# Layer 0 feed-forward of a small language-model tower: centring moved into the transposition back, second norm divided anew, up projection in 64-row halves

## The chip, the cores and the metric

The kernel runs on one core of one Trainium2 chip. The metric is the device time of that core in microseconds, the median of three runs. Each core has a matrix engine (PE, with its weight loads listed apart as PEld), a vector engine (DVE), an engine for activation functions (ACT), a general-purpose engine (POOL) and a queue engine for transfers (SP). Each works through its own queue in order, and they meet through semaphores.

## What is computed

64 sequences of 200 tokens go through a tower: token and position embedding with a norm, two layers of a frequency filter with a feed-forward each, one attention stage, and one stage of eight experts with the best two taken for each token. The part that matters here is the feed-forward with its two norms in each of the two layers:

```python
x = _ln(x, ln0_w, ln0_b)
for l in range(L):
    f = jnp.fft.rfft(x, axis=1, norm='ortho')
    ...
    x = _ln(y + x, fln_w[l], fln_b[l])
    h = jax.nn.gelu(jnp.einsum('bsh,hf->bsf', x, d1_w[l]) + d1_b[l], approximate=False)
    h = jnp.einsum('bsf,fh->bsh', h, d2_w[l]) + d2_b[l]
    x = _ln(h + x, iln_w[l], iln_b[l])
```

HID is 64 and DFF is 256. The norm subtracts the mean over the 64 values of a token and divides by the root of their variance.

## The kernel before

Tokens lie on 100 partitions (half a sequence), so that 64 sequences make 128 tiles of 100 tokens by 64 values, held in `X` (input and output of a layer) and `Z` (after the filter). The filter is a convolution along the tokens: for each of the 64 values two float32 matmuls of 100 weight columns and 128 moving columns (lines 466 and 467), four values to a step, each step stored to `Z` by DVE (line 476).

The feed-forward works on groups of `GT` = 8 tiles; there are 16 groups, and 400 columns (`NC`) to a group once tokens are turned onto the free axis, two tiles stacked on the 128 partitions. In layer 0 all 16 groups run in a stage of their own. In layer 1 the same code runs two groups (`AHEAD`), and the other 14 run inside the attention stage in code of their own (names with `x_`), which the change doesn't touch. A group goes through these steps:

- first norm: DVE sums `Z` (`f_SUM`, line 515) and centres it (`f_CEN`, 517), ACT squares (`f_SQ`, 578), DVE sums the squares (`f_SS`, 523), POOL adds epsilon and takes the power -0.5 (`f_RS`, 602 and 604), DVE scales (`f_XN`, 529);
- transposition in: four transposes on PE into `f_PT` (623), and ACT applies the norm's weight and bias on the way out to `f_XT` (584);
- up projection: four float32 matmuls of 400 columns into four PSUM tiles `f_PH` (633). Weights `D1Z` have 128 rows of which 64 are zeros, so that each matmul takes one of the two stacked tiles. A float32 matmul shows as two instructions. ACT takes Gelu of each (`f_G`, 593);
- down projection: four matmuls in column halves into `f_PY` (642), and DVE adds bias and residual (`f_R`, 538);
- transposition back: four transposes on PE into `f_PR` (651);
- second norm: sum (515) and centring (517) by DVE, read from PSUM, square by ACT (578), sum of squares by DVE (523), epsilon and power by POOL (602, 604), and in layer 0 the product into `X` by POOL (609); in layer 1 three DVE products and sums with the last weights (550, 553, 556).

The order on each engine is written by hand, by `pipelined(eng, count, unroll, stages)`: in step n it runs each stage of its list in turn, for group n minus the stage's lag. The same list says what runs ahead of what. In layer 0, PE has transposition in at lag 1, down at 2, transposition back at 3, up at 1. DVE has scale in 1, centre in 0, residual 3, squares in 0, squares out 4, centre out 3. ACT has square in 0, affine 1, Gelu 1, square out 3. POOL has rstd in 0, rstd out 4, scale out 4. Tiles between engines are double, and waits named `late` and `first` guard their reuse. Each layer's stage ends with all engines, and the next convolution begins only then. Constants (`EYE`, weights) are set up at the start, beside the gather of the embeddings by POOL.

Of the kernel before, what the change touches and what calls it, by code (L numbers as in the profile page):

```python
# [15 lines left out]
HID = 64  # L16
# [67 lines left out]
def build(nc, x, emb, pos, ln0_w, ln0_b, cw, fln_w, fln_b, d1_w, d1_b, d2_w, d2_b, iln_w, iln_b,  # L84
# [16 lines left out]
    with ctx:  # L101

        X = sb(ctx, "X", [P, TILES, HID])
        EYE = sb(ctx, "EYE", [P, P])
        NHALF = sb(ctx, "NHALF", [P, GT])
        EPS_T, EPS_L = sb(ctx, "EPS_T", [P, GT]), sb(ctx, "EPS_L", [P, GT])
        D1Z = sb(ctx, "D1Z", [P, LAYERS, 2, DFF])
        D2 = sb(ctx, "D2", [P, LAYERS, 2, HID])
# [37 lines left out]
        with ExitStack() as st:  # L146
# [187 lines left out]
            def _(dve):  # L334
                nc.vector.memset(D1Z[:], 0.0).then_inc(sem("cleared"), 1)
                for tile, value in ((NHALF, -0.5), (EPS_T, EPS_TOK), (EPS_L, EPS_LN)):
                    nc.vector.memset(tile[:], value)
# [91 lines left out]
                for i in range(4):  # L429
                    link(nc.vector.tensor_scalar(src[i], src[i], INV[:, i:i + 1], None, ALU.mult))  # L430
                    link(nc.vector.tensor_copy(dst[i], src[i]))
                    nc.vector.tensor_tensor(dst[i][HID:], src[i][HID:], dst[i][HID:], ALU.subtract)
                link(nc.vector.reduce_sum(BSUM[:], BN[:].rearrange("p h d -> p d h"), AX_X))
                nc.vector.tensor_scalar(BSUM[:], BSUM[:], 0.5, None, ALU.mult)
# [4 lines left out]
        for l in range(LAYERS):  # L439
# [46 lines left out]
            with ExitStack() as st:  # L486
# [25 lines left out]
                def _(dve):  # L512
# [27 lines left out]

                    def centre_out(g, b):
                        dve.wait_ge(sem("f_rt"), gb + g + 1)
                        if late(g):
                            dve.wait_ge(sem("f_norm1"), gb + g - 1)
                        centre(1, PR[:], g, b)

                    def affine_out(g, b):

                        dve.wait_ge(sem("f_rs1"), gb + g + 1)
                        nc.vector.tensor_tensor(HB[b][:], CEN[b][:, 1], RS[b][:, 1, :].unsqueeze(2).broadcast_to([S, GT, HID]),  # L550
                                                ALU.mult).then_inc(sem("f_norm1"), 1)
# [15 lines left out]
                    if last_layer:  # L567
                        pipelined(dve, count, 2, [(centre_in, 0), (scale_in, 1), (squares_in, 0), (residual, 2),
                                                  (centre_out, 2), (squares_out, 2), (affine_out, 3)])
                    else:  # L570
                        pipelined(dve, count, 2, [(scale_in, 1), (centre_in, 0), (residual, 3), (squares_in, 0),
                                                  (squares_out, 4), (centre_out, 3)])

                @block.scalar
                def _(act):
                    def square(k, g, b):
                        act.wait_ge(sem(f"f_cen{k}"), gb + g + 1)
                        nc.scalar.activation(SQ[b][:, k], CEN[b][:, k], ACT.Square, scale=HID ** -0.5).then_inc(sem(f"f_sq{k}"), 1)  # L578

# [19 lines left out]
                def _(pool):  # L599
                    def rstd(k, g, b):  # L600
                        pool.wait_ge(sem(f"f_ss{k}"), gb + g + 1)
                        nc.gpsimd.tensor_tensor(RS[b][:, k, :], SS[b][:, k, :], EPS_T[0:S, :], ALU.add).then_inc(sem(f"f_var{k}"), 1)
                        pool.wait_ge(sem(f"f_var{k}"), gb + g + 1)
                        nc.gpsimd.tensor_tensor(RS[b][:, k, :], RS[b][:, k, :], NHALF[0:S, 0:GT],
                                                ALU.pow).then_inc(sem(f"f_rs{k}"), 1)

                    def scale_out(g, b):
                        pool.wait_ge(sem("f_rs1"), gb + g + 1)
                        nc.gpsimd.tensor_tensor(X[0:S, ds(g * GT, GT), :], CEN[b][:, 1],
                                                RS[b][:, 1, :].unsqueeze(2).broadcast_to([S, GT, HID]),  # L610
                                                ALU.mult).then_inc(sem("f_norm1"), 1)
                    pipelined(pool, count, 2, [(lambda g, b: rstd(0, g, b), 0),
                                               (lambda g, b: rstd(1, g, b), 2 if last_layer else 4)]
                              + ([] if last_layer else [(scale_out, 4)]))

                @block.tensor
                def _(pe):
# [9 lines left out]
                    def up(g, b):  # L627
                        pe.wait_ge(sem("f_xt_sb"), gb + g + 1)
                        for i in range(4):
                            par, c = divmod(i, 2)  # L630
# [15 lines left out]
                    def transpose_out(g, b):  # L646
# [904 lines left out]
```

## Time and profile before

| | |
|---|---|
| median of three runs | 1556.65 us (1556.4 to 1556.91) |
| span of the profiled execution | 1554.3 us |
| PE busy | 1301.0 us (84%) |
| DVE busy | 951.4 us (61%) |
| ACT busy | 888.0 us (57%) |
| POOL busy | 566.0 us (36%) |
| layer 0 feed-forward | about 238 to 354 us |
| layer 1, its two groups | about 411 to 442 us |

The profile is one execution. Its times are microseconds from the span's start. Busy shares are averages over stages with different limits, so the two stretches that the change touches are read apart: as windows, and as a timeline, which lists instructions in order of start, neighbours of the same form merged (x8 is eight of them), with their duration and in square brackets the idle time of the engine before them and what ended it. A start is exact; the end of a matmul is modelled.

### The profile page before, as it was taken

What the parts mean: (1) busy time and instruction counts of PE and PEld (TensorE: products, weight loads), DVE (VectorE), ACT (ScalarE), POOL (GpSimd) and SP (SyncE); (2) the same over time, 40 slices, a digit from 0 to 9 for tenths busy, and PEclk for the clock granted to TensorE, in tenths of its full rate; (3) what the DMA queues carried; (4) which work ended last, traced back from release to release, by engine and by line L of the source; (5) the groups of instructions that cost most, each with busy time, mean ns of one, the idle gap of its engine ahead of it and who ended that gap; (6) DMA issues with size and microseconds to landing.
All of it is one profiled execution on the core that took longest, in us unless ns stands there. A gap on an engine that the chain in (4) does not pass through costs nothing. (4 is left out here: it accounts for less than half of the span.)

```text
span 1554.3 us, 26977 instructions
## 1 busy us (share of the span) xinstructions
PE 1301.0 (84%) x9184; PEld 777.7 (50%) x9184; DVE 951.4 (61%) x1807; ACT 888.0 (57%) x1530; POOL 566.0 (36%) x613
## 2 busy tenths in 40 slices
PE   0220395988759999999999999999899999999997
PEld 0120383447526666666666666666444444444443
DVE  1265324972356666666666666665677777777774
ACT  1010003760137777777777777776677777777775
POOL 5647201980011122222222222211454564555553
PEclk9999997998869999999999999999899999999999
DMA  3611221002000000000000000000000000000000
GB/s 58 126 31 23 68 77 33 1 0 75 25 0 1 1 1 0 0 0 0 0 0 0 0 0 0 0 1 1 1 11 7 6 11 5 5 11 5 11 5 11
DMA packets 55686, 23.84 MB, mean 15 GB/s; under 512 B 37945, under 2 KB 53727, under 8 KB 55583
## 3 DMA queue, kind: packets, MB, share of 16 engines
q1 hardware_dynamic: 52355, 19.92, 5.7%
q0 software_dynamic: 3200, 3.28, 1.0%
q8 instruction: 29, 0.48, 0.1%
q14 instruction: 18, 0.15, 0.0%
q10 hardware_dynamic: 84, 0.01, 0.0%
HBM read 19.06 MB, written 4.12 MB: 15 GB/s over the span
## 5 line engine op out<-in xcount | busy, mean ns | idle before, releaser
L1411 ACT ACTIVATE m_G<-m_PH,B1S,SC 128x400 f32<-128x400 f32 x512 | 309.3, 689 | 69.9 <-PE m_PH L1454 69.9
L1015 ACT ACTIVATE a_AT<-a_PS,SC 100x800 f32<-100x800 f32 x256 | 237.4, 927 | 82.7 <-PE a_PS L1123 80.1
L1137 PE MATMUL a_PO<-a_AT,a_U 100*64 100x200 f32 x2048 | 228.7, 344 | 0.2 <-ACT a_AT L1015 0.2
L843 DVE TENSOR_TENSOR a_TS<-a_PTT,a_TS 64x400 f16<-64x400 f32 x256 | 146.4, 572 | 102.5 <-ACT a_TS L994 97.7
L1122 PE MATMUL a_PS<-a_TS,a_H 128*100 128x200 f16 x1024 | 200.8, 254 | 0.0
L1123 PE MATMUL a_PS<-a_TS,a_L 128*100 128x200 f16 x1024 | 196.3, 250 | 0.0
L1469 PE MATMUL m_PY<-m_G,W2S 128*64 128x400 f32 x1024 | 194.6, 502 | 0.0
L1373 POOL TENSOR_TENSOR m_ACC<-m_ACC,m_YW 128x400 f32<-128x400 f32 x112 | 115.6, 1032 | 157.3 <-DVE m_YW L1312 157.3
L1453 PE MATMUL m_PH<-m_H,W1S 128*128 128x400 f16 x512 | 172.5, 337 | 0.0
L1454 PE MATMUL m_PH<-m_L,W1S 128*128 128x400 f16 x512 | 171.7, 335 | 0.0
L1137 PEld LDWEIGHTS a_PO<-a_AT,a_U 100*64 100x64 f32 x2048 | 126.6, 136 | 84.3 <-issue 49.5
L994 ACT CAST a_TS<-a_PTT 64x400 f16<-64x400 f32 x256 | 124.1, 485 | 70.8 <-PE a_PTT L1081 67.7
L942 POOL TENSOR_TENSOR a_RS<-a_SS,EPS_L 100x4 f32<-100x4 f32 x32 | 6.5, 202 | 428.2 <-DVE a_SS L819 428.2
L466 PE MATMUL YP<-X,T 100*100 100x128 f32 x256 | 78.7, 396 | 98.4 <-PEq L146 92.1
L1122 PEld LDWEIGHTS a_PS<-a_TS,a_H 128*100 128x100 f16 x1024 | 128.0, 125 | 44.5 <-issue 28.2
L835 DVE COPY a_U<-a_PU 100x512 f32<-100x512 f32 x128 | 88.4, 691 | 74.3 <-PE a_PU L1073 72.8
L1123 PEld LDWEIGHTS a_PS<-a_TS,a_L 128*100 128x100 f16 x1024 | 128.3, 125 | 8.6 <-issue 2.9
L1312 DVE SCALAR_TENSOR_TENSOR m_YW<-m_PY,B2S,m_WBS 128x400 f32<-128x400 f32 x128 | 81.1, 634 | 65.3 <-PE m_PY L1469 50.1
L278 POOL DMA_INDIRECT X<-in_L_tok_item_emb_dram,IDX x100 | 104.1, 1041 | 39.8 <-issue 30.1
L578 ACT ACTIVATE f_SQ<-f_CEN 100x512 f32<-100x512 f32 x36 | 21.2, 622 | 157.5 <-DVE f_CEN L517 157.5
L466 PEld LDWEIGHTS YP<-X,T 100*100 100x100 f32 x256 | 48.2, 191 | 106.9 <-issue 98.9
L1469 PEld LDWEIGHTS m_PY<-m_G,W2S 128*64 128x64 f32 x1024 | 72.2, 137 | 54.2 <-issue 50.5
(211 smaller groups left out, 2269.8 us busy)
## 6 DMA issues: line engine op xcount, KB each, us to landing
T<-kernels_dram SPq DMA_DIRECT2D x32, 312.5 KB
out_dram<-m_OUT SPq DMA_DIRECT2D x16, 200.0 KB
X<-in_L_tok_item_emb_dram,IDX POOLq DMA_INDIRECT x100, 2.5
W1N<-in_L_ffn_W_dram SPq DMA_DIRECT2D x2, 512.0 KB
POS<-in_L_tok_pos_emb_dram SPq DMA_DIRECT2D x2, 350.0 KB
turn_dram<-X SPq DMA_DIRECT2D x1, 672.0 KB
X<-turn_dram SPq DMA_DIRECT2D x1, 672.0 KB
W1R<-in_L_ffn_W_dram SPq DMA_DIRECT2D x1, 512.0 KB
```

The costliest lines, as they stand in the source:

```text
L466: nc.tensor.matmul(yp, T[b][:, c, 0:S], xh, start=True, stop=False)
L843: nc.vector.tensor_tensor(ts[other, h % 2, :], PTT[own, 0:NC], ts[own, h % 2, :], ALU.subtract).then_inc(sem("a_tlow"), 1)
L994: nc.scalar.copy(TS[h // 2 % 2][own, h % 2, :], PTT[own, 0:NC]).then_inc(sem("a_tcast"), 1)
L1015: nc.scalar.activation(AT[k][:], PS[k][0:S, :, 0:NC], ACT.Tanh, scale=SC[0:S, 0:1]).then_inc(sem("a_tanh"), 1)
L1122: nc.tensor.matmul(o, H2[b][:, cols], q, start=True, stop=False)
L1123: last = nc.tensor.matmul(o, L2[b][:, cols], q, start=False, stop=True)
L1137: last = nc.tensor.matmul(PO[bb * HID:(bb + 1) * HID, 0:SEQ], U[b][:, 2 * bb + jc, h, :], AT[h % 2][:, bb, jc * SEQ:(jc + 1) * SEQ], start ...
L1373: nc.gpsimd.tensor_tensor(ACC[b][:], ACC[b][:], YW[e % 2][:], ALU.add).then_inc(sem("m_acc"), 1)
L1411: nc.scalar.activation(G[e % 2][:, k, c, :], PH[i][:, 0:NC], ACT.Gelu, bias=B1S[:, e, c:c + 1], scale=SC[:, 2:3]).then_inc(sem("m_gelu"), 1)
L1453: nc.tensor.matmul(PH[i][:, 0:NC], w, EH2[b][:, k, :], start=True, stop=False)
L1454: nc.tensor.matmul(PH[i][:, 0:NC], w, EL2[b][:, k, :], start=False, stop=True).then_inc(sem("m_h"), 1)
L1469: last = nc.tensor.matmul(PY[k * HID:(k + 1) * HID, 0:NC], W2S[:, e, c, :], G[e % 2][:, k, c, :], start=(c == 0), stop=(c == 1))
```

## The change

The transposition back becomes a true matmul with `CMAT` in place of the identity: the identity with 1/64 subtracted within each 64-wide block, so that its result is already centred. The DVE passes of sum and centring for the second norm go; ACT copies the centred values out of PSUM, POOL squares them (without the factor 1/64, hence the epsilon times 64 in `EPS_T64` and the factor of 8 at the end), DVE sums and then does the final product. The up projection takes only the 64 rows that hold weights, with its four matmuls ordered so that the two halves alternate. `CMAT` is built at set-up. Lags and orders on all four engines change in layer 0; in layer 1's two groups the order of PE stays.

```diff
@@ set-up
+        CMAT = sb(ctx, "CMAT", [P, P])
+        EPS_T64 = sb(ctx, "EPS_T64", [P, GT])
...
+                link(nc.vector.tensor_copy(CMAT[:], EYE[:]))
+                for half in range(2):
+                    r = slice(half * HID, (half + 1) * HID)
+                    nc.vector.tensor_scalar(CMAT[r, r], CMAT[r, r], -1.0 / HID, None, ALU.add)
@@ DVE
-                    def centre_out(g, b):
-                        dve.wait_ge(sem("f_rt"), gb + g + 1)
-                        if late(g):
-                            dve.wait_ge(sem("f_norm1"), gb + g - 1)
-                        centre(1, PR[:], g, b)
+                    def scale_out(g, b):
+                        dve.wait_ge(sem("f_rs1"), gb + g + 1)
+                        nc.vector.scalar_tensor_tensor(X[0:S, ds(g * GT, GT), :], CEN[b][:, 1], float(HID) ** 0.5,
+                                                       RS[b][:, 1, :].unsqueeze(2).broadcast_to([S, GT, HID]),
+                                                       ALU.mult, ALU.mult).then_inc(sem("f_norm1"), 1)
...
                     if last_layer:
                         pipelined(dve, count, 2, [(centre_in, 0), (scale_in, 1), (squares_in, 0), (residual, 2),
-                                                  (centre_out, 2), (squares_out, 2), (affine_out, 3)])
+                                                  (squares_out, 2), (affine_out, 3)])
                     else:
-                        pipelined(dve, count, 2, [(scale_in, 1), (centre_in, 0), (residual, 3), (squares_in, 0),
-                                                  (squares_out, 4), (centre_out, 3)])
+                        pipelined(dve, count, 2, [(squares_out, 4), (centre_in, 0), (scale_out, 5), (scale_in, 1),
+                                                  (squares_in, 0), (residual, 2)])
@@ ACT
+                    def copy_out(g, b):
+                        act.wait_ge(sem("f_rt"), gb + g + 1)
+                        if late(g):
+                            act.wait_ge(sem("f_norm1"), gb + g - 1)
+                        nc.scalar.copy(CEN[b][:, 1], PR[:]).then_inc(sem("f_cen1"), 1)
...
-                    pipelined(act, count, 2, [(lambda g, b: square(0, g, b), 0), (affine, 1),
-                                               (gelu, 1), (lambda g, b: square(1, g, b), 2 if last_layer else 3)])
+                    if last_layer:
+                        pipelined(act, count, 2, [(square_in, 0), (affine, 1), (gelu, 1), (copy_out, 2)])
+                    else:
+                        pipelined(act, count, 2, [(square_in, 0), (copy_out, 3), (affine, 1), (gelu, 1)])
@@ POOL
-                    def scale_out(g, b):
...
-                    pipelined(pool, count, 2, [(lambda g, b: rstd(0, g, b), 0),
-                                               (lambda g, b: rstd(1, g, b), 2 if last_layer else 4)]
-                              + ([] if last_layer else [(scale_out, 4)]))
+                    def square_out(g, b):
+                        pool.wait_ge(sem("f_cen1"), gb + g + 1)
+                        nc.gpsimd.tensor_tensor(SQ[b][:, 1], CEN[b][:, 1], CEN[b][:, 1], ALU.mult).then_inc(sem("f_sq1"), 1)
+                    if last_layer:
+                        pipelined(pool, count, 2, [(lambda g, b: rstd(0, g, b), 0), (square_out, 2),
+                                                   (lambda g, b: rstd(1, g, b), 2)])
+                    else:
+                        pipelined(pool, count, 2, [(lambda g, b: rstd(1, g, b), 4), (square_out, 3),
+                                                   (lambda g, b: rstd(0, g, b), 0)])
@@ PE
                         for i in range(4):
-                            par, c = divmod(i, 2)
+                            c, par = divmod(i, 2)
+                            r = slice(par * HID, (par + 1) * HID)
                             if not first(g):
                                 pe.wait_ge(sem("f_gelu"), 4 * (gb + g) + i - 3)
-                            nc.tensor.matmul(PH[i][:, 0:NC], D1Z[:, l, par, c * P:(c + 1) * P], XT[b][:],
+                            nc.tensor.matmul(PH[i][:, 0:NC], D1Z[r, l, par, c * P:(c + 1) * P], XT[b][r, :],
                                              start=True, stop=True).then_inc(sem("f_h"), 1)
...
                         for p in range(GT // 2):
-                            last = nc.tensor.transpose(PR[:, 2 * p:2 * p + 2, :], R[b][:, p * S:(p + 1) * S],
-                                                       EYE[:])
+                            last = nc.tensor.matmul(PR[:, 2 * p:2 * p + 2, :], R[b][:, p * S:(p + 1) * S], CMAT[:],
+                                                    start=True, stop=True)
                         last.then_inc(sem("f_rt"), 1)
...
                     else:
-                        pipelined(pe, count, 2, [(transpose_in, 1), (down, 2), (transpose_out, 3), (up, 1)])
+                        pipelined(pe, count, 2, [(down, 2), (transpose_in, 1), (up, 1), (transpose_out, 2)])
```

## Rows read from the trace of the kernel before

**Rows 1.** Windows: stretch, length; busy PE, PEld, DVE, ACT, POOL; PEclk, DMA share, GB/s.

```profile
290.00:340.00 50.00, 46.77 (x218) 24.64 (x216) 44.27 (x70) 35.52 (x63) 46.11 (x46) 1.00 0.00 0
```

**Rows 2.** Timeline of one period, layer 0: start, us, engine, line, operation, names, count.

```profile
292.69 1.56 PE L642 MATMUL f_PY<-f_G,D 128*64 128x400 f32 x8 [0.38 <-ACT f_G L593]
...
294.19 0.65 PE L651 MATMUL f_PR<-EYE,f_R 128*100 128x128 f32 x4
...
294.67 2.85 PE L633 MATMUL f_PH<-f_XT,D1Z 128*128 128x400 f32 x8
...
295.54 2.61 ACT L593 ACTIVATE f_G<-f_PH,D1B 128x400 f32<-128x400 f32 x4 [1.34 <-PE f_PH L633]
...
297.36 0.51 PE L623 MATMUL f_PT<-EYE,f_XN 100*128 100x100 f32 x4
...
298.20 1.56 PE L642 MATMUL f_PY<-f_G,D 128*64 128x400 f32 x8 [0.34 <-ACT f_G L593]
```

**Rows 3.** Timeline at the start of layer 0's feed-forward.

```profile
252.02 0.93 PE L623 MATMUL f_PT<-EYE,f_XN 100*128 100x100 f32 x4 [14.62 <-DVE f_XN L529]
...
254.57 4.59 PE L633 MATMUL f_PH<-f_XT,D1Z 128*128 128x400 f32 x8 [1.63 <-ACT f_XT L584]
...
256.31 0.59 ACT L593 ACTIVATE f_G<-f_PH,D1B 128x400 f32<-128x400 f32 x1 [0.49 <-PE f_PH L633]
...
259.85 1.56 PE L642 MATMUL f_PY<-f_G,D 128*64 128x400 f32 x8 [0.34 <-ACT f_G L593]
```

**Rows 4.** Timeline at its end: down of the last group, first matmul of the convolution.

```profile
342.53 1.56 PE L642 MATMUL f_PY<-f_G,D 128*64 128x400 f32 x8 [0.69 <-ACT f_G L593]
...
354.12 0.72 PE L466 MATMUL YP<-X,T 100*100 100x128 f32 x2 [6.30 <-PEq L486]
```

**Rows 5.** POOL: timeline in the same period, then lines 604 and 955 (ns, min/median/max).

```profile
294.40 0.20 POOL L602 TENSOR_TENSOR f_RS<-f_SS,EPS_T 100x8 f32<-100x8 f32 x1
...
296.28 0.20 POOL L602 TENSOR_TENSOR f_RS<-f_SS,EPS_T 100x8 f32<-100x8 f32 x1
...
298.82 1.04 POOL L609 TENSOR_TENSOR X<-f_CEN,f_RS 100x512 f32 x1 [0.20 <-POOL f_RS L604]
...
L604 POOL TENSOR_TENSOR f_RS<-f_RS,NHALF x36: 1635/1637/2083, 249.5 to 437.8; 100x8 f32<-100x8 f32 x36
...
L955 POOL TENSOR_TENSOR x_HB<-x_HB,LASTW x14: 1267/1272/1276, 511.2 to 1031.3; 100x512 f32<-100x512 f32 x14
```

**Rows 6.** Timeline of layer 1, from down of group 0 to down of group 1.

```profile
423.94 1.56 PE L642 MATMUL f_PY<-f_G,D 128*64 128x400 f32 x8 [0.68 <-ACT f_G L593]
...
426.04 0.68 ACT L584 ACTIVATE f_XT<-f_PT,FB,FW 128x400 f32<-128x400 f32 x1 [2.15 <-PE f_PT L623]
...
426.77 2.95 PE L633 MATMUL f_PH<-f_XT,D1Z 128*128 128x400 f32 x8 [0.78 <-ACT f_XT L584]
...
427.75 2.61 ACT L593 ACTIVATE f_G<-f_PH,D1B 128x400 f32<-128x400 f32 x4 [1.03 <-PE f_PH L633]
...
430.41 1.56 PE L642 MATMUL f_PY<-f_G,D 128*64 128x400 f32 x8 [0.25 <-ACT f_G L593]
```

**Rows 7.** ACT squares: two in a row (timeline); groups by form (busy us, mean ns).

```profile
298.05 1.14 ACT L578 ACTIVATE f_SQ<-f_CEN 100x512 f32<-100x512 f32 x2
...
L578 ACT ACTIVATE f_SQ<-f_CEN 100x512 f32<-100x512 f32 x35 | 20.6, 622 | 88.3 <-DVE f_CEN L517 88.3
...
L982 ACT ACTIVATE a_SQ<-a_CEN 100x256 f32<-100x256 f32 x13 | 5.3, 408 | 6.9 <-DVE a_CEN L814 6.9
```

**Rows 8.** Convolution: two stores in a row (timeline), and its weight loads (line 466).

```profile
357.92 1.02 DVE L476 TENSOR_TENSOR Z<-YP,CBIAS 100x512 f32<-100x512 f32 x1 [7.28 <-PE YP L467]
...
361.42 1.02 DVE L476 TENSOR_TENSOR Z<-YP,CBIAS 100x512 f32<-100x512 f32 x1 [2.48 <-PE YP L467]
...
L466 PEld LDWEIGHTS YP<-X,T x256: 182/183/292, 181.2 to 409.2; 100*100 100x100 f32 x128
```

**Rows 9.** DVE timeline: the first operation after the constants are set up.

```profile
118.57 1.29 DVE L345 TENSOR_TENSOR X<-X,POS 128x1024 f32<-128x1024 f32 x1 [6.49 <-DMA X<-in_L_tok_item_emb_dram,IDX]
```

More of the change, by code:

```diff
@@ L335, in _ @@
                 nc.vector.memset(D1Z[:], 0.0).then_inc(sem("cleared"), 1)
-                for tile, value in ((NHALF, -0.5), (EPS_T, EPS_TOK), (EPS_L, EPS_LN)):
+                for tile, value in ((NHALF, -0.5), (EPS_T, EPS_TOK), (EPS_L, EPS_LN), (EPS_T64, EPS_TOK * HID)):
                     nc.vector.memset(tile[:], value)
@@ L539, in residual @@
                                                        ALU.add).then_inc(sem("f_r"), 1)
-                    def centre_out(g, b):
-                        dve.wait_ge(sem("f_rt"), gb + g + 1)
-                        if late(g):
-                            dve.wait_ge(sem("f_norm1"), gb + g - 1)
-                        centre(1, PR[:], g, b)
+                    def scale_out(g, b):
[3 more added lines that the diff above has]
+                                                       ALU.mult, ALU.mult).then_inc(sem("f_norm1"), 1)
                     def affine_out(g, b):
                         dve.wait_ge(sem("f_rs1"), gb + g + 1)
-                        nc.vector.tensor_tensor(HB[b][:], CEN[b][:, 1], RS[b][:, 1, :].unsqueeze(2).broadcast_to([S, GT, HID]),
-                                                ALU.mult).then_inc(sem("f_norm1"), 1)
+                        nc.vector.scalar_tensor_tensor(HB[b][:], CEN[b][:, 1], float(HID) ** 0.5,
+                                                       RS[b][:, 1, :].unsqueeze(2).broadcast_to([S, GT, HID]),
+                                                       ALU.mult, ALU.mult).then_inc(sem("f_norm1"), 1)
                         dve.wait_ge(sem("f_norm1"), gb + g + 1)
@@ L568, in _, with square_in @@
                         pipelined(dve, count, 2, [(centre_in, 0), (scale_in, 1), (squares_in, 0), (residual, 2),
-                                                  (centre_out, 2), (squares_out, 2), (affine_out, 3)])
+                                                  (squares_out, 2), (affine_out, 3)])
                     else:
-                        pipelined(dve, count, 2, [(scale_in, 1), (centre_in, 0), (residual, 3), (squares_in, 0),
-                                                  (squares_out, 4), (centre_out, 3)])
+                        pipelined(dve, count, 2, [(squares_out, 4), (centre_in, 0), (scale_out, 5), (scale_in, 1),
+                                                  (squares_in, 0), (residual, 2)])
                 @block.scalar
                 def _(act):
-                    def square(k, g, b):
-                        act.wait_ge(sem(f"f_cen{k}"), gb + g + 1)
-                        nc.scalar.activation(SQ[b][:, k], CEN[b][:, k], ACT.Square, scale=HID ** -0.5).then_inc(sem(f"f_sq{k}"), 1)
+                    def square_in(g, b):
+                        act.wait_ge(sem("f_cen0"), gb + g + 1)
+                        nc.scalar.activation(SQ[b][:, 0], CEN[b][:, 0], ACT.Square, scale=HID ** -0.5).then_inc(sem("f_sq0"), 1)
+                    def copy_out(g, b):
[3 more added lines that the diff above has]
+                        nc.scalar.copy(CEN[b][:, 1], PR[:]).then_inc(sem("f_cen1"), 1)
                     def affine(g, b):
@@ L601, in rstd @@
                         pool.wait_ge(sem(f"f_ss{k}"), gb + g + 1)
-                        nc.gpsimd.tensor_tensor(RS[b][:, k, :], SS[b][:, k, :], EPS_T[0:S, :], ALU.add).then_inc(sem(f"f_var{k}"), 1)
+                        nc.gpsimd.tensor_tensor(RS[b][:, k, :], SS[b][:, k, :], (EPS_T, EPS_T64)[k][0:S, :], ALU.add).then_inc(sem(f"f_var{k}"), 1)
                         pool.wait_ge(sem(f"f_var{k}"), gb + g + 1)
@@ L605, in rstd @@
                                                 ALU.pow).then_inc(sem(f"f_rs{k}"), 1)
-                    def scale_out(g, b):
[L608 to L611, printed above, removed]
-                    pipelined(pool, count, 2, [(lambda g, b: rstd(0, g, b), 0),
-                                               (lambda g, b: rstd(1, g, b), 2 if last_layer else 4)]
-                              + ([] if last_layer else [(scale_out, 4)]))
+                    def square_out(g, b):
[7 more added lines that the diff above has]
+                                                   (lambda g, b: rstd(0, g, b), 0)])
                 @block.tensor
@@ L629, in up @@
                         for i in range(4):
-                            par, c = divmod(i, 2)
+                            c, par = divmod(i, 2)
+                            r = slice(par * HID, (par + 1) * HID)
                             if not first(g):
                                 pe.wait_ge(sem("f_gelu"), 4 * (gb + g) + i - 3)
-                            nc.tensor.matmul(PH[i][:, 0:NC], D1Z[:, l, par, c * P:(c + 1) * P], XT[b][:],
+                            nc.tensor.matmul(PH[i][:, 0:NC], D1Z[r, l, par, c * P:(c + 1) * P], XT[b][r, :],
                                              start=True, stop=True).then_inc(sem("f_h"), 1)
```

## The prediction

> **What bounds the kernel now.** The change lives in the feed-forward of layer 0 (16 groups of 8 tiles) and in two groups of layer 1 that share its code. I read the stage windows first: between 290 and 340 us PE is busy 46.8 of 50 us, POOL 46.1, DVE 44.3, ACT 35.5, at granted clock 1.00 [rows 1]. Four engines near full say little; the order within one period says which wait ends last. So next the timeline of one period [rows 2]. The down projection starts at 292.69 and again at 298.20: 5.51 us. Follow the waits from one to the next: down holds PE for 1.50 us (292.69 to 294.19), the transposition back for 0.48 (to 294.67), the first Gelu starts 0.87 after the up projection (295.54), four Gelus take 2.61 (they end at 298.15), and 0.05 later down starts again. The sum is 5.51: this loop of PE and ACT sets the pace. What lies beside it: the transposition in runs at 297.36 under the Gelus, and the scale with bias that follows it (XT, on ACT) runs under down. The Gelus are paced by PE: (2.61 - 0.593)/3 = 0.67 us apart, and up's four matmuls leave PE free after 2.69 us (294.67 to 297.36), 0.67 each. Down starts go from 259.85 (group 0) to 342.53 (group 15) [rows 3, 4]: 15 periods of 5.51 us. POOL is as full: an rstd takes 1.88 us uncrossed (294.40 to 296.28), 2.54 the other (296.28 to 298.82), where DVE multiplies XN beside it (the pow runs from 1.635 to 2.083 us), then 1.04 for the product [rows 5]. POOL must shrink or hold for any gain, but it isn't what I expect to decide.
>
> **The order on PE, the largest term.** Before, a step is transposition in (g-1), down (g-2), transposition back (g-3), up (g-1). After, it is down (g-2), transposition in (g-1), up (g-1), transposition back (g-2). Up(g-1) needs XT(g-1), which needs the transposition in, which now stands behind down(g-2), which waits for the last Gelu of g-2. So the four are one chain from Gelu to Gelu; nothing runs ahead any more. Layer 1's two groups already run in that order, so the trace has its length [rows 6]: down 423.94, XT on ACT 426.04 (2.10 later, the transposition in between), up 426.77 (0.73), first Gelu 427.75 (0.98), down again 430.41 (2.61 + 0.05). That is 6.47 us against 5.51, at full clock. Edits two and three change terms of it.
>
> **Up as 64-row halves.** Four matmuls with K=128 (half of it zeros) become four with K=64, two by two on different rows. Unseen in the trace. Upper bound: no overlap, 2.69 as now. Lower bound: the down projection, whose pairs use different columns, takes 1.50 for four such matmuls of 400 columns [rows 2], where one after another they would take 2.69. In between: if only weight loads don't overlap, 8 loads at 0.218 (next part) = 1.75. I take 1.6; both measured neighbours with halves are nearer to that. The Trainium skill, "TensorE: Matmul & The Clock Gate", Part 3, says that matmuls on different row groups run at once, which by itself gives the 1.5 end. The Trainium skill, "TensorEngine Tiling (Array Packing)", Key Properties, says that a change of tiling mode drains TensorE; this speaks against the change, since up is now a third mode between two full-width transpositions, and no row here prices that drain; each 0.1 us of it would add 1.5 us to the sum. With halves the Gelus no longer wait for PE singly. Their own pace: two squares of 0.622 us take 1.14 together [rows 7], so 0.10 of each is overlapped; 0.593 + 3 x 0.49 = 2.05 us for four. The ACT path of a period is 2.10 + 0.73 + 0.98 + 2.05 + 0.05 = 5.91 us.
>
> **The transposition back as a matmul.** It was 4 transposes, 0.48 us of PE. Now it is 4 float32 matmuls with 100 weight columns and 128 moving columns. Nearest rows: the convolution, with exactly 100 weight columns and 128 moving ones in float32. Its stores are 3.50 us apart (357.92 to 361.42) for 8 such matmuls, each as two instructions; with a load of 0.183 us ahead of each of the two it is bound by loads [rows 8], 0.437 per matmul and 0.218 per instruction. So 4 x 0.437 = 1.75 us. Lower bound 0.48 (no dearer than the transposes); I take 1.75, the same shape. It stands between up(g-1) and down(g-1) on PE, so the PE path of a period is 2.10 + 0.73 + 1.6 + 1.75 = 6.18 us (6.08 with 1.5, 6.33 with 1.75 for up). That exceeds the ACT path of 5.91 and is my period. The next down is queued behind this matmul; the residual it waits for is 0.63 long and ends some 2.25 us after the start of down, well ahead of it.
>
> **Second norm.** DVE loses the sum and the centring from PSUM (2 x 0.69) and gains the final scale (0.69, bounded by the same shapes): 44.3/50 x 5.51 = 4.9 us in a period [rows 1] become 4.2, under 6.18, so nothing. ACT swaps a square for a copy of 512 from PSUM: 0.62 for about 0.6; ACT waits then for the transposition in anyway, so nothing. POOL swaps a product of 1.04 for a square with two full operands: 1.27 (nearest row, the product with LASTW, 1267 to 1276 ns [rows 5]). Its sum is 1.88 + 1.32 + 1.88 = 5.08 uncrossed, up to 0.43 more for each pow crossed by a DVE product and 0.3 for the square: 6.2 at most. Close under my period, hidden; the waits it adds (square after the copy, rstd of the first norm queued behind the square on POOL, XN behind that on DVE) leave XN ready about 6.4 us after the last Gelu that precedes its centring, while PE asks for it at 6.18 + 1.5 = 7.7.
>
> **Ends of the stage.** Start: DVE now centres group 1 before it waits for the first rstd, so ACT's square of it no longer delays XT(0). The transposition in ends at 252.02 + 0.93 = 252.95 [rows 3]; XT and up follow at 253.0 and 253.7 instead of 254.57. Cold (halves or not) the first Gelu comes 1.74 later; the second pair another 1.33 (half clock), then two Gelus 1.1: down(0) at 253.7 + 4.2 = 257.9, not 259.85. Without overlap: 259.0. Down(15) is then at 257.9 + 15 x 6.18 = 350.6 against 342.53: +8.1 us. Drain: before, from down(15) to the convolution 11.59 us (342.53 to 354.12) [rows 4]. After: residual ends +2.25; the square of group 14, copied after the last Gelu, lets its row sum follow at 2.25 to 2.95, its rstd to 4.9; then the square of 15 (1.3), sum 0.7, rstd 2.0, scale 0.7, and 0.35 to the first matmul: 10.05. -1.5 us. Setting up CMAT is three short DVE operations and a memset; DVE then idles 6.49 us for the gather [rows 9], which hides them; without that cover, about 0.6 us. Layer 1's pair: up(0) at half clock saves about 1.0, the second up and its Gelus 0.3 (PE path 1.6 + 1.75 = 3.35 for 0.98 + 2.61 + 0.05 = 3.64), copy and POOL square save 0.2 on sum, centring and square, and two longer transpositions back cost 1.1 at the end, where nothing hides them: -0.4 together.
>
> **Sum.** +8.1 - 1.5 - 0.4 = +6.2 us. The profiled span is 1554.3 us, 2.35 below the median of 1556.65; what lies around the span stays, so 1562.9 us. A measurement of this kernel tells about 0.2% (3.1 us) from no change; this is 0.4%.
>
> **Rivals.**
> Halves that don't overlap, the change not doing what it says: period 2.10 + 0.73 + 2.69 + 1.75 = 7.27, down(15) at 259.0 + 109.05 = 368.05, +25.5; drain -1.5, layer 1 +2: 1582.7 us. Against it: column halves do overlap [rows 2]. For it: waits stand between the matmuls of up, and none within down. Chance 0.14.
> Transposition back cheap (under 1.3 us, loads hidden): the ACT path of 5.91 decides, down(15) at 346.55, +4.0; drain -1.5, layer 1 -1.5: 1557.7 us. Chance 0.12.
> POOL at its upper sum, 6.2 to 6.3: down(15) at 352.4, +9.9 - 1.9: 1564.6 us. Chance 0.07.
> Faster: Gelus freed from PE run at ACT's element rate. A square of 512 takes 622 ns, of 256 takes 408 [rows 7]: 0.83 ns an element, so four Gelus take 0.593 + 3 x 0.333 = 1.59 us. With the transposition back under 0.9 us the period is 2.10 + 0.73 + 0.98 + 1.59 + 0.05 = 5.45; it wins from 5.6 down. Down(15) at 257.5 + 81.75 = 339.3, -3.3; drain -1.5, layer 1 -1.9: 1550 us. Against: squares in a row show 0.52 apart, not 0.43, and it needs two unseen prices at their low end. Chance 0.06.
> My forecast has 0.61.
>
> **Range and chances.** The forecast's case runs from 1561 (period 6.08) to about 1567 (6.45). Adding the cheap transposition and POOL gives 1557 to 1572, the upper part for up to 0.6 us more in each period than my 6.18, for costs that no row shows; left out are the first and the last rival, 0.20. Faster by over 0.2% (under 1553.5) 0.06; within it 0.15 (the cheap transposition and the low edge of mine); slower 0.79.
>
> **What would show it.** Starts of down 6.1 to 6.4 us apart instead of 5.51; XT on ACT starting 2.1 us after each down, with ACT idle before it; up's eight instructions in 1.5 to 1.8 us; the transposition back as eight matmul instructions over 1.75 us; Gelus about 0.49 apart; POOL with idle time again; the convolution of layer 1 starting near 360.7. The prediction is wrong if down starts stay within 5.6, if PE pulls the transposition in ahead of down, if the weight loads of the new matmuls overlap, or if POOL shows no idle time and a longer period.

## The result and the profile after

The changed kernel takes 1562.65 us (median of five runs, 1561.91 to 1565.35) against 1556.4 for the kernel before beside it: ratio 1.0042, interval 1.003 to 1.0055. It is slower, by 0.42%. The forecast was 1562.9.

The profiled span grew from 1554.3 to 1560.1 us. Cut at the stages, the 5.8 us are: 1.8 less ahead of the change (the last store of layer 0's convolution starts at 235.61 instead of 237.44, in code that the change hardly touches), 6.2 more from there to the first matmul of layer 1's convolution, nothing over layer 1's two groups, and 1.4 more in the untouched attention and expert stages. The change costs what its own stage shows.

The window that answers to [rows 1], of the changed kernel, with the same columns (length; busy PE, PEld, DVE, ACT, POOL; granted clock, DMA):

```profile
290.00:340.00 50.00, 39.60 (x231) 23.13 (x231) 36.81 (x59) 30.47 (x57) 42.76 (x43) 1.00 0.00 0
```

Every engine is less busy at full clock: PE 39.6 us instead of 46.8, DVE 36.8 instead of 44.3, and POOL, the busiest, 42.8 instead of 46.1. That is how a chain looks: no engine is short of time, each waits for another. One period in the timeline, the rows that answer to [rows 2]:

```profile
294.15 1.56 PE L659 MATMUL f_PY<-f_G,D 128*64 128x400 f32 x8 [0.40 <-ACT f_G L606]
...
295.09 1.04 POOL L624 TENSOR_TENSOR f_SQ<-f_CEN 100x512 f32<-100x512 f32 x1 [0.74 <-ACT f_CEN L591]
295.64 0.56 PE L639 MATMUL f_PT<-EYE,f_XN 100*128 100x100 f32 x4
...
296.24 0.68 ACT L597 ACTIVATE f_XT<-f_PT,FB,FW 128x400 f32<-128x400 f32 x1 [1.24 <-PE f_PT L639]
...
297.06 1.72 PE L650 MATMUL f_PH<-f_XT,D1Z 64*128 64x400 f32 x8 [0.85 <-ACT f_XT L597]
...
298.03 2.05 ACT L606 ACTIVATE f_G<-f_PH,D1B 128x400 f32<-128x400 f32 x4 [1.10 <-PE f_PH L650]
...
298.71 1.12 PE L668 MATMUL f_PR<-CMAT,f_R 128*100 128x128 f32 x8
...
300.13 1.56 PE L659 MATMUL f_PY<-f_G,D 128*64 128x400 f32 x8 [0.30 <-ACT f_G L606]
```

From down (294.15) it is 2.09 us to XT, 0.82 to up, 0.97 to the first Gelu, 2.05 for four Gelus and 0.05 to the next down: 5.98 us. Where down starts 0.13 behind the last Gelu a period is 6.06; the fourteen from the second down to the last average 6.02. Read the brackets: XT waits 1.24 us for the transposition in, up 0.85 for XT, the Gelus 1.10 for up, down 0.30 for the Gelus. And read what isn't in the chain: the transposition back (line 668) ends at 299.83, 0.25 us before the last Gelu does. Nothing in the chain waits for it.

The start, which answers to [rows 3], then the same engine at the end [rows 4]:

```profile
252.06 3.04 PE L650 MATMUL f_PH<-f_XT,D1Z 64*128 64x400 f32 x8 [0.77 <-ACT f_XT L597]
...
256.26 2.94 PE L659 MATMUL f_PY<-f_G,D 128*64 128x400 f32 x8 [1.16 <-ACT f_G L606]
...
259.13 0.93 PE L639 MATMUL f_PT<-EYE,f_XN 100*128 100x100 f32 x4
...
263.90 1.56 PE L659 MATMUL f_PY<-f_G,D 128*64 128x400 f32 x8 [0.41 <-ACT f_G L606]
...
348.17 1.56 PE L659 MATMUL f_PY<-f_G,D 128*64 128x400 f32 x8 [0.47 <-ACT f_G L606]
...
358.52 0.72 PE L472 MATMUL YP<-X,T 100*100 100x128 f32 x2 [6.93 <-PEq L492]
```

The first down takes 2.94 us instead of 1.56: TensorE's lower clock, 1.2 instead of 2.4 GHz. The period that it opens is 7.64 us long. Windows of 4 us, the changed kernel first and the kernel before second, give the granted clock (the column after the counts):

```profile
256.00:260.00 4.00, 3.74 (x12) 1.39 (x12) 1.44 (x3) 0.73 (x2) 1.84 (x2) 0.50 0.00 0
260.00:264.00 4.00, 2.82 (x19) 1.70 (x20) 1.77 (x3) 2.88 (x6) 0.00 (x0) 0.96 0.00 0
```

```profile
256.00:260.00 4.00, 3.66 (x13) 2.00 (x13) 1.98 (x3) 2.58 (x5) 0.67 (x1) 0.76 0.00 0
```

Before, up kept PE at work from 254.57 to 259 and the clock rose on the way; with halves up is over after 3.04 us, PE idles 1.16 for the Gelus, and in this execution the full clock comes only about 260.

### The profile page after: what moved, and what is told of

Read it like the earlier page. It is cut to its first block and busy times, and to the rows that moved or that the text cites. A ratio compares the mean times of both kernels' runs of the same rounds, so it can differ in the third digit from the quotient of the medians.

```text
span 1560.1 us, 27110 instructions
## 1 busy us (share of the span) xinstructions
PE 1294.2 (83%) x9256; PEld 776.2 (50%) x9256; DVE 936.4 (60%) x1791; ACT 882.8 (57%) x1530; POOL 569.8 (37%) x615
## 5 line engine op out<-in xcount | busy, mean ns | idle before, releaser
L1324 DVE COPY m_WBS<-m_PW 128x400 f32<-128x400 f32 x128 | 73.2, 572 | 30.4 <-PE m_PW L1480 25.5
```

## The experiments

All runs are compared with the kernel before, run beside them on the same chip (1556.6 to 1557.4 us). The first question is which of the edits costs the time; the second, why the transposition back was so much cheaper than I had priced it; the third, what a better order or layout gives.

**PE's order alone.** The kernel before, with

```diff
-pipelined(pe, count, 2, [(transpose_in, 1), (down, 2), (transpose_out, 3), (up, 1)])
+pipelined(pe, count, 2, [(down, 2), (transpose_in, 1), (transpose_out, 3), (up, 1)])
```

> The kernel before with one edit: in layer 0 PE takes down (lag 2) ahead of the transposition in (lag 1); up keeps its 128 rows, the transposition back stays four transposes at lag 3. My theory (the serial chain down, transposition in, XT, up, Gelu sets the pace): the transposition back hides under XT, a period is 2.10 + 0.73 + 0.98 + 2.61 + 0.05 = 6.47 us as read in layer 1, so 15 x 0.96 = 14 us slower than before, about 1570.5 us. Rival (the order is harmless, the time of the change comes from the new matmuls and the second norm): within 2 us of before.

1573.94 us, ratio 1.011 (1.0095 to 1.0125). Its timeline:

```profile
305.83 1.56 PE L642 MATMUL f_PY<-f_G,D 128*64 128x400 f32 x8 [0.68 <-ACT f_G L593]
...
307.93 0.68 ACT L584 ACTIVATE f_XT<-f_PT,FB,FW 128x400 f32<-128x400 f32 x1 [1.11 <-PE f_PT L623]
...
308.75 2.95 PE L633 MATMUL f_PH<-f_XT,D1Z 128*128 128x400 f32 x8 [0.41 <-ACT f_XT L584]
...
309.72 2.61 ACT L593 ACTIVATE f_G<-f_PH,D1B 128x400 f32<-128x400 f32 x4 [1.10 <-PE f_PH L633]
```

The chain is there, with layer 1's lengths, but 0.82 instead of 0.73 from XT to up inside the loop, and 0.12 behind the last Gelu: 6.62 us from down to down in the loop and 6.47 outside it. Those lengths make 1.6 of the 3.4 us by which the time lies above my expectation. So the order by itself costs 17 us, and the rival falls.

**Halves alone.** The kernel before, with the change's edit of `up` and the matching order of the Gelus:

```diff
-                            par, c = divmod(i, 2)
+                            c, par = divmod(i, 2)
+                            r = slice(par * HID, (par + 1) * HID)
...
-                            nc.tensor.matmul(PH[i][:, 0:NC], D1Z[:, l, par, c * P:(c + 1) * P], XT[b][:],
+                            nc.tensor.matmul(PH[i][:, 0:NC], D1Z[r, l, par, c * P:(c + 1) * P], XT[b][r, :],
```

> The kernel before with one edit: the up projection as 64-row halves, with the order of its matmuls and Gelus that goes with it. If the loop of PE and ACT alone set the pace before: 1.50 + 0.48 + 0.97 + 2.05 + 0.05 = 5.05 us a period, 7 us faster, about 1549.5 us. Rival (POOL's own sum, 1.88 + 2.54 + 1.04 = 5.46 us and small gaps, is the next bound): period near 5.5, the same time as before within 1.5 us, with POOL free of idle time.

1555.0 us, ratio 0.9987 (0.9978 to 0.9997): a gain that the interval barely shows. From its timeline, POOL's rows around a down:

```profile
294.31 1.64 POOL L604 TENSOR_TENSOR f_RS<-f_RS,NHALF 100x8 f32<-100x8 f32 x1
...
296.19 2.07 POOL L604 TENSOR_TENSOR f_RS<-f_RS,NHALF 100x8 f32<-100x8 f32 x1
...
297.31 1.56 PE L643 MATMUL f_PY<-f_G,D 128*64 128x400 f32 x8
...
298.46 1.04 POOL L609 TENSOR_TENSOR X<-f_CEN,f_RS 100x512 f32 x1 [0.20 <-POOL f_RS L604]
...
299.83 1.64 POOL L604 TENSOR_TENSOR f_RS<-f_RS,NHALF 100x8 f32<-100x8 f32 x1
```

From pow to pow 5.52 us, hardly a gap: the rival held. The halves take 0.46 us out of the loop of PE and ACT, and POOL was waiting right behind it. Two bounds lay on top of each other in the kernel before. The halves' own effect is still seen: the Gelus take 2.05 us, and the first down comes at half clock here too (2.93 us).

**The changed kernel with full rows** (the edit above undone):

> The changed kernel with the up projection back on 128 rows. My theory (halves overlap and free the Gelus from PE's pace): four Gelus take 2.61 us again instead of 2.05, PE is held 2.69 by up, period 6.5 us against 6.02, 14 x 0.48 = +7 us, less up to 1.5 us since PE stays busier at the start, so that down and transposition in of the first groups (2.86 + 0.93 us at half clock in the changed kernel) may find the full clock: 1568 to 1570 us. Rival (the halves bring nothing in place, the Gelus take as long for another reason): within 1 us of the changed kernel.

1572.24 us, ratio 1.0102 (1.0086 to 1.0119), 9.6 us above the changed kernel and above the range that I expected. From its timeline:

```profile
259.31 1.56 PE L658 MATMUL f_PY<-f_G,D 128*64 128x400 f32 x8 [0.68 <-ACT f_G L606]
...
305.81 1.56 PE L658 MATMUL f_PY<-f_G,D 128*64 128x400 f32 x8
...
308.71 2.95 PE L649 MATMUL f_PH<-f_XT,D1Z 128*128 128x400 f32 x8 [0.85 <-ACT f_XT L597]
309.69 2.61 ACT L606 ACTIVATE f_G<-f_PH,D1B 128x400 f32<-128x400 f32 x4 [1.10 <-PE f_PH L649]
...
311.50 1.04 PE L667 MATMUL f_PR<-CMAT,f_R 128*100 128x128 f32 x8
```

Up holds PE for 2.79 us, the transposition back another 0.97 (to down at 312.47): 6.66 a period. The last Gelu ended 0.17 us before that down, so here PE's path is the longer. At its start the first down takes 1.56 us, at full clock, as in the kernel before. In the chain the halves are worth 0.64 us a period, outside it nearly nothing. This run differs from the one with PE's order alone by the new transposition back and the new second norm only (with the lags that go with them), and their ratios, 1.0102 and 1.011, lie within each other's intervals: no cost of these two edits is seen. The order costs some 17 us, the halves win back some 10.

**The transposition in ahead again.** The changed kernel with PE's order [(transpose_in, 1), (down, 2), (up, 1), (transpose_out, 2)]:

> The changed kernel with one edit: in layer 0 PE takes the transposition in (lag 1) ahead of down (lag 2) again. My theory: the chain from Gelu to Gelu loses the transposition in and most of XT; ACT's own queue (square 0.55, copy 0.6, XT 0.7) gives 1.95 + 0.97 + 2.05 + 0.05 = 5.02 us, POOL's sum (1.88 + 1.04 + 2.3) about 5.2 to 5.3, so a period of 5.2 to 5.4 us, 10 to 12 us faster than the changed kernel and 4 to 6 faster than before: 1550 to 1553 us. Rival (the wait on XN, which POOL's rstd delays, takes the place of the chain and blocks down behind it on PE): period 5.8 or more, within 4 us of the changed kernel.

1557.98 us, ratio 1.0007 (0.9998 to 1.0016). It gives 4.7 us back and not the 10 that I expected; the period in the loop is 5.95. My rival named the wait for XN, but put it down to POOL's rstd. The timeline shows what delays it:

```profile
296.50 0.63 DVE L544 SCALAR_TENSOR_TENSOR f_R<-f_PY,D2B,f_XT 128x400 f32<-128x400 f32 x1 [1.64 <-PE f_PY L659]
297.05 0.68 DVE L529 TENSOR_REDUCE f_SS<-f_SQ 100x8 f32<-100x512 f32 x1
297.64 0.68 DVE L521 TENSOR_REDUCE f_SUM<-Z 100x8 f32 x1
298.36 0.69 DVE L523 SCALAR_TENSOR_TENSOR f_CEN<-f_SUM,Z 100x512 f32<-100x512 f32 x1
298.97 0.68 DVE L549 SCALAR_TENSOR_TENSOR X<-f_CEN,f_RS 100x512 f32 x1
299.57 0.69 DVE L535 TENSOR_TENSOR f_XN<-f_CEN,f_RS 100x512 f32<-100x512 f32 x1
...
300.31 0.56 PE L639 MATMUL f_PT<-EYE,f_XN 100*128 100x100 f32 x4 [1.27 <-DVE f_XN L535]
...
300.80 1.56 PE L659 MATMUL f_PY<-f_G,D 128*64 128x400 f32 x8
```

The residual, at lag 2, waits 1.64 us for down (294.89), and five operations later, with no wait for rstd, comes XN. The transposition in waits 1.27 us for it, and the next down stands right behind. A loop through down and DVE's queue took the place of the chain, at nearly its length. So the transposition in is late in the changed kernel as well; PE's order isn't free to change alone.

**XN first on DVE**, on top: [(scale_in, 1), (squares_out, 4), (centre_in, 0), (scale_out, 5), (squares_in, 0), (residual, 2)].

> The changed kernel with the transposition in ahead of down on PE, and on DVE the first norm's scale (XN) at the head of the step instead of behind the sum of squares, the centring and the final scale. In the run with PE's order alone, residual, row sum, sum, centring, final scale and XN stood one behind the other (3.76 us), then transposition in 0.5 and down 1.6: the period of 5.95. My theory: with XN first that loop falls to about 0.6 + 0.7 + 0.6 + 1.6 and a wait for rstd, and what is left is ACT's queue (5.02) and POOL's sum (1.88 + 1.04 + 1.88 and up to 0.4): 5.1 to 5.3 us, 15 x 0.7 = 10 us faster than with PE's order alone, about 1548 us, 0.5% faster than before. Rival (POOL's rstd of the first norm, now behind the square, ends too late for XN): period above 5.5 and no gain over before.

**XT first on ACT**, on top of that: [(affine, 1), (square_in, 0), (copy_out, 3), (gelu, 1)].

> The same with XT also first in ACT's step, ahead of square and copy. If ACT's queue (square 0.55, copy 0.6, XT 0.7 between the last Gelu and up) sets the pace, the period falls by 0.1 to 0.3 us and the time by 1.5 to 4 us. If POOL's sum does, the time stays within 1 us; square and copy come later then, which could also delay POOL's square and cost up to 3 us.

1570.49 us (1.0098, 1.0081 to 1.0115) and 1571.1 us (1.0097, 1.0081 to 1.0114). My theory falls (I had expected 1548 us); the rival holds. Timeline of the first:

```profile
294.54 0.69 DVE L535 TENSOR_TENSOR f_XN<-f_CEN,f_RS 100x512 f32<-100x512 f32 x1 [2.43 <-POOL f_RS L619]
...
296.46 0.69 DVE L523 SCALAR_TENSOR_TENSOR f_CEN<-f_SUM,Z 100x512 f32<-100x512 f32 x1
...
297.18 0.63 ACT L585 ACTIVATE f_SQ<-f_CEN 100x512 f32<-100x512 f32 x1 [2.03 <-DVE f_CEN L523]
297.79 0.59 ACT L591 COPY f_CEN<-f_PR 100x512 f32<-100x512 f32 x1
...
298.45 1.04 POOL L624 TENSOR_TENSOR f_SQ<-f_CEN 100x512 f32<-100x512 f32 x1 [0.62 <-ACT f_CEN L591]
...
299.73 1.64 POOL L619 TENSOR_TENSOR f_RS<-f_RS,NHALF 100x8 f32<-100x8 f32 x1
...
301.39 0.69 DVE L535 TENSOR_TENSOR f_XN<-f_CEN,f_RS 100x512 f32<-100x512 f32 x1 [2.32 <-POOL f_RS L619]
```

XN, two sums, centring, ACT's square, the copy queued behind it, POOL's square, which waits 0.62 us for that copy, rstd queued behind the square, and XN again: 6.85 us through three queues. XT isn't a step of that loop, and the second run, which moves it, takes the same time.

**Lags apart.** The changed kernel with the residual and all that follows it one step later:

```diff
+pipelined(dve, count, 2, [(centre_in, 0), (scale_in, 1), (residual, 3), (squares_in, 0),
+                          (scale_out, 6), (squares_out, 5)])
...
+pipelined(act, count, 2, [(square_in, 0), (affine, 1), (copy_out, 4), (gelu, 1)])
...
+pipelined(pool, count, 2, [(lambda g, b: rstd(0, g, b), 0), (lambda g, b: rstd(1, g, b), 5),
+                           (square_out, 4)])
...
+pipelined(pe, count, 2, [(transpose_in, 1), (down, 2), (up, 1), (transpose_out, 3)])
```

> The changed kernel with new orders in layer 0: on PE transposition in (1), down (2), up (1), transposition back (3); on DVE centre in, XN (1), residual (3), squares in, final scale (6), squares out (5); on ACT square, XT (1), copy (4), Gelu; on POOL rstd in, rstd out (5), square (4). My theory (the two earlier orders lost their time in loops that pass DVE's residual or ACT's and POOL's queue within one step; with the residual at lag 3 those loops span two steps): what is left is POOL's sum, 1.88 + 1.88 + 1.04 and about 0.4 = 5.2 us, against 5.51 before and 6.02 in the changed kernel. 15 x 0.3 and 2 to 3 us at the ends faster than before: 1549 to 1552 us. Rival (XN still waits for rstd within the step): period 5.5 or more and a time within 2 us of before or above.

1559.1 us, ratio 1.0015 (1.0006 to 1.0024): the rival's time, but not its wait, as XN follows DVE's centring without one. The first steps take 4.6 to 5.3 us (down at 263.68, 268.31, 273.59, 278.29, 283.07); in the loop behind them a period is 5.56 to 5.71. There two operations lie on each other that didn't before; the timeline, and line 549 with its durations (ns, min/median/max), which in the changed kernel were 680/689/692:

```profile
295.26 1.03 POOL L624 TENSOR_TENSOR f_SQ<-f_CEN 100x512 f32<-100x512 f32 x1
295.44 1.40 DVE L549 SCALAR_TENSOR_TENSOR X<-f_CEN,f_RS 100x512 f32 x1 [0.42 <-POOL f_RS L619]
...
L549 DVE SCALAR_TENSOR_TENSOR X<-f_CEN,f_RS x16: 682/1398/1520, 279.3 to 355.4; 100x512 f32<-100x512 f32 x8, 100x512 f32 x8
```

DVE's final scale takes twice its time beside POOL's square. The first final scale (279.32) comes just behind a square and takes 0.68 us, in a period of 4.78; the second (284.05) lies beside one and takes 1.52, in a period of 5.71. So the longer period sets in with the overlap; how much of the 5.6 us it explains is not tested.

**Transposes back again**, in the changed kernel:

> The changed kernel with the transposition back as four transposes against the identity again; the centring of the second norm is left out by it, nothing else. If my price of 1.75 us for the new matmuls had been right and PE's path decided, the time would fall by (6.18 - 5.98) x 14 = 3 us. If, as the trace of the changed kernel says, they take 1.0 us and lie under the Gelus, the period stays at 6.0 and only the ends gain: 0 to 1.5 us.

1562.86 us, the time of the changed kernel (1562.65). Its second down and its last:

```profile
264.94 1.56 PE L659 MATMUL f_PY<-f_G,D 128*64 128x400 f32 x8 [0.88 <-ACT f_G L606]
...
349.21 1.56 PE L659 MATMUL f_PY<-f_G,D 128*64 128x400 f32 x8 [0.94 <-ACT f_G L606]
```

They are the same 14 x 6.02 us apart as in the changed kernel. The new matmuls cost the chain nothing. My price had them decide.

**Neighbouring values in the convolution.** The changed kernel with another read of `X`, for the straight operand and the swapped one; it filters other values than the filter asks for and computes another result:

```diff
-                            xh = X[0:S, :, h]
+                            xh = X[0:S, 2 * h:2 * h + 2, :].rearrange("s a b -> s (a b)")
-                            swap = xh.rearrange("s (b u) -> s b u", u=2)[:, :, ::-1]
+                            swap = xh
```

> The changed kernel with the convolution's moving operand read as 128 neighbouring values instead of 128 values 64 apart, both for the straight and the swapped half; it thus filters other values than it should, and the convolution's result is another one. It asks why the nearest row for the transposition back (100 weight columns, 128 moving: 0.218 us an instruction) was double what the new matmul took (0.14 with its latency, 0.11 between starts). If weight loads bind, as I read the row: steps stay 3.49 us apart. If the stride of the moving operand does: a step of 8 matmuls falls towards 2 us, unless the filter's transfers then bind; up to 30 x 1.5 = 45 us off the time.

1517.09 us, one run, 45.6 us under the changed kernel. Two of its stores, and the weight loads of line 473:

```profile
190.84 1.04 DVE L482 TENSOR_TENSOR Z<-YP,CBIAS 100x512 f32<-100x512 f32 x1 [0.71 <-PE YP L473]
...
192.59 1.04 DVE L482 TENSOR_TENSOR Z<-YP,CBIAS 100x512 f32<-100x512 f32 x1 [0.71 <-PE YP L473]
...
L473 PEld LDWEIGHTS YP<-X,T x256: 167/167/291, 183.5 to 367.2; 100*100 100x100 f32 x128
```

1.75 us a step instead of 3.49, exactly half, 0.109 us an instruction. A weight load shows 167 ns, as long as that of the new matmul in the changed kernel (median 167), and they overlap. What made the convolution's row slow [rows 8] was the moving operand, read 64 values (256 bytes) apart; the weights are read as before. The Trainium skill, in "Advanced Engine Details and Errata", SBUF Cachelines, tells of 16-byte lines in SBUF, full speed while successive accesses stay in a line, and a penalty where each goes to another. The trace agrees at both ends: values 256 bytes apart take 0.218 us an instruction, neighbours 0.109, as do pairs turned round (next run), which stay within such a line. Where between these the cost begins, no run here shows.

**The same read without its stride, values unchanged.** Layer 1's convolution reads what the final scale of layer 0 wrote, so the scale can write it in order. On the kernel before:

```diff
+        XL = X[:].rearrange("p t h -> p (t h)").rearrange("p (h t) -> p h t", t=TILES)
...
-                            xh = X[0:S, :, h]
+                            xh = X[0:S, :, h] if l == 0 else XL[0:S, h, :]
...
-                        nc.gpsimd.tensor_tensor(X[0:S, ds(g * GT, GT), :], CEN[b][:, 1],
+                        nc.gpsimd.tensor_tensor(XL[0:S, :, ds(g * GT, GT)].rearrange("p h t -> p t h"), CEN[b][:, 1],
```

> The kernel before with one edit: POOL's final scale of layer 0 writes X with the 128 tiles of one value side by side, and the convolution of layer 1 reads its moving operand there as neighbours (swapped half: pairs turned round). If the stride of the moving operand costs half the convolution, as the run with neighbouring values says, 16 steps fall from 3.49 to 1.8 or 2.3 us: 19 to 27 us off, about 1532 us. It is less by what POOL pays for writing 512 bytes apart (a product of 1.04 us in a period where POOL has no idle time), and if the swapped half still counts as strided, only half of it comes: 1543 us.

1533.36 us, ratio 0.9844 (0.9828 to 0.9859), 24 us off, as expected. Stores of layer 1's convolution are 1.75 us apart; the swapped half, pairs turned round, costs nothing more:

```profile
362.04 1.04 DVE L477 TENSOR_TENSOR Z<-YP,CBIAS 100x512 f32<-100x512 f32 x1 [0.71 <-PE YP L468]
363.79 1.04 DVE L477 TENSOR_TENSOR Z<-YP,CBIAS 100x512 f32<-100x512 f32 x1 [0.71 <-PE YP L468]
```

POOL's strided product shows a median of 1.098 us instead of 1.042.

**With the lags apart.** The changed kernel with the lags of the run above and this layout, so that DVE writes `X` with the stride:

> Both together, with the final scale on DVE: the sum of what the two bring. With the period of 5.2 and a convolution step of 1.8 to 2.3: 1524 to 1532 us. If writing with stride costs DVE more than 0.69 us, the period of layer 0 shows it.

1536.75 us, ratio 0.9874 (0.9859 to 0.9889), 3.4 us above the layout alone and above what I expected. The period in the loop is 5.79 to 5.95 us. DVE pays for the strided write: its final scale takes 1.02 us at the least and 1.76 in the median (line 550), against 0.68 and 1.40 with the lags apart alone.

**With the halves,** on the kernel before:

> The kernel before with the halves of the up projection (alone: 1.8 us off) and the layout of X for layer 1's convolution (alone: 24 us off). They touch different stages, so if they add up: 1531 to 1532 us. If POOL, which sets the period of 5.5 us once the halves are in, pays for the strided writing (1.10 against 1.04 us for its product), the period rises by 0.06 us and the halves' gain shrinks to about 1 us: 1532 to 1533 us.

1528.55 us, ratio 0.9815 (0.9802 to 0.9828), the fastest kernel that computes what the kernel before does, and 34 us under the changed one. It takes 4.8 us off the layout alone, where halves alone gave 1.8, and lies below both of my expectations. The first down of layer 1, with halves alone and then with both, shows where most of that difference lies in the two profiled executions:

```profile
421.45 2.93 PE L643 MATMUL f_PY<-f_G,D 128*64 128x400 f32 x8 [1.16 <-ACT f_G L593]
```

```profile
397.18 1.56 PE L644 MATMUL f_PY<-f_G,D 128*64 128x400 f32 x8 [1.16 <-ACT f_G L594]
```

The second down follows after 8.77 us with halves alone, after 5.91 here. The granted clock over the first down is 0.50 and 1.00. From the transposition in on, PE started its work at the same distances in both, to 0.01 us: so the halves don't hold the clock back each time.

## Why the prediction was right, and where not

The direction, the main cause (the chain) and the time came out, 0.25 us from the median. But a hit that close is luck: it comes of misses that cancel, and one step failed, the one that named what sets the period.

- **The chain.** Right, and the main thing. Forecast 2.10, 0.73, 0.98, 2.05, 0.05; measured 2.09, 0.82, 0.97, 2.05, 0.05. The order alone showed it without the other edits.
- **Up as halves.** Taken at 1.6 us, measured 1.65 (297.06 to 298.71) and 1.55 outside the loop. The halves overlap; that they don't was the rival at 1582.7. Up begins 0.82 us behind XT in the loop and 0.73 outside it, and in the run with the order alone, whose up has full rows, it is 0.82 and 0.73 too. The Trainium skill, in "TensorEngine Tiling (Array Packing)", Key Properties, says that a change of tiling mode drains TensorE. No cost of it is seen on the way into up; on the way out it is at most the 0.05 to 0.15 us by which up's four matmuls hold PE longer than down's four (1.50).
- **The transposition back as a matmul, the failed step.** "I take 1.75, the same shape." It takes about 0.9 us of PE: its instructions start 0.11 us apart. The row of the convolution had the same shape but not the same access, and I put its 0.437 us down to weight loads because a load of 0.183 us stood before each matmul. The run with neighbouring values shows that it was the stride of the moving operand. The Trainium skill, in "Advanced Engine Details and Errata", SBUF Cachelines, would have pointed at it, had I weighed it. So PE's path of 6.18 us, "my period", didn't decide; ACT's did, which I had at 5.91 and which measured 5.98 to 6.06. That is the mechanism of the rival with the cheap transposition, to which I gave a chance of 0.12 and 1557.7 us. It missed by terms of its own: +0.2 us at the first down, +1.7 in the period behind it (7.64 for 5.91), +1.5 in the other 14 (0.11 each, most of it from XT to up), +0.3 in the drain, +1.5 in layer 1, and -0.4 in code that the change hardly touches. They come to 1562.5.
- **Start.** From the convolution's last store, the first down came after 20.65 us instead of 22.41: -1.8, forecast -1.95. But the next period was 7.64 us and not 6.18. I had left down and the transposition in at full clock, and they ran at half. +1.5 us, not foreseen.
- **Periods.** 14 of 6.02 against 77.55 us before: +6.7; forecast, with 14 of 6.18, +9.0.
- **Drain.** 10.35 us against 11.59: -1.2, forecast -1.5 (the terms that I listed add up to 9.95 us and not to 10.05).
- **Sum for layer 0.** +6.2, forecast +6.5. Periods shorter than forecast (-2.25: the failed step, less what ACT's path ran over) were paid back by the clock (+1.5), the drain (+0.3) and the start (+0.2).
- **Layer 1.** Forecast -0.4, measured 0.0 (from last store to the next stage 32.06 and 32.09 us). The same thing: its first down starts 0.8 us sooner (12.81 us behind the last store instead of 13.63), but takes 2.94 us at half clock.
- **Second norm.** Hidden, as forecast. POOL's square of one tile takes 1.04 us, not the 1.27 of the product of two. DVE and ACT have room.
- **Faster rival.** Its 0.43 us between Gelus didn't come; they start 0.49 apart, as I took.

## What to carry to other kernels

In a pipeline written out by hand, a stage's place in an engine's order is a price of its own: follow one group from wait to wait through all queues, and see whether a stage that ran ahead still does; here some 1.1 us a period went that way in one line (6.62 for 5.51), and three attempts to mend it by order alone met another loop within one step. When an operation is priced by its nearest row, compare the access as well as the shape. And before a gain is counted, sum the next engine's period: the halves took 0.46 us out of the loop of PE and ACT, and POOL's own period behind it kept all but a little. And when two runs of nearly the same kernel differ by some us, compare the granted clock at the start of each stage first.

## What the runs showed of the hardware

- A float32 matmul instruction of 128 moving columns takes 0.218 us when they lie 256 bytes apart and 0.109 us when they are neighbours, or pairs turned round; over 256 instructions of a layer that is 28 us (256 x 0.109), of which the run with layer 1's values in order brought some 24.
- Float32 matmuls on 64-row halves overlap in pairs as those on column halves do: 1.55 to 1.65 us for four of 400 columns, 2.69 on full rows.
- Faster matmuls can hold the clock back, but don't always. In the profiles of the four kernels with full rows the first down of either layer ran at full clock (1.56 us). In those of the ten kernels with halves it ran at half clock (2.93 to 2.94 us) in nine at layer 0 and in five at layer 1, and at full clock in the others, where PE had started the same work at the same distances since the transposition in. What decides it is open.
- DVE's final scale (two tiles and a constant, 100x512 values) slows when POOL's square runs beside it: 1.40 us instead of 0.69 on DVE, while the square kept its 1.03.
- A write with a stride costs by engine: POOL's product 1.098 us instead of 1.042, DVE's final scale 1.02 instead of 0.68.
